# A whole stack image in memory, and the maximum split before it is transposed, in a flamingo-style attention stage

### Which function is being tuned?

```python
x = x + jnp.tanh(g_xattn[0]) * _L0_xattn_ref(_layernorm(x, axis=-1), ctx_1024, ctx_1024, mask, Wq, bq, Wk, bk, Wv, bv, Wo, bo)

def _L0_xattn_ref(Q, K, V, mask, Wq, bq, Wk, bk, Wv, bv, Wo, bo):
    q = _split_heads(Q @ Wq.T + bq)
    k = _split_heads(K @ Wk.T + bk)
    v = _split_heads(V @ Wv.T + bv)
    scores = jnp.einsum('bhqd,bhkd->bhqk', q, k) / np.sqrt(D_HEAD).astype(np.float32)
    scores = jnp.where(mask == 0, jnp.float32(-1000000000.0), scores)
    attn = jax.nn.softmax(scores, axis=-1)
    ctx = jnp.einsum('bhqk,bhkd->bhqd', attn, v)
    b, h, s, d = ctx.shape
    ctx = ctx.transpose(0, 2, 1, 3).reshape(b, s, h * d)
    return ctx @ Wo.T + bo
```

### What was edited?

The stack image now lies in memory whole, for all 64 pairs, with its constant rows (zeros, ones, mask) written once before the stage. Each projection is written to it in three transfers (one for each block of rows, of 128 KB), and read back in two (one for each head group, 51 rows of 4 KB), in place of one write and eight reads; the weights' rows are loaded in another order, so that a partition of `stg` holds what is contiguous in the image. The maximum is split in its high and low part by three VectorE operations ahead of its transposition; ScalarE alone moves the result out, and two transfers place it instead of four. VectorE's order of steps changes: the projection's low part and the first unit's maximum come before `normalise_out`, and the second unit's maximum and the split before `stats`.

```diff
@@ -220,33 +220,50 @@
...
+        constant = tmp("constant", [P, 4, NB * PT], BF16)
...
-        NL = 11
+        NL = 24
...
         def _(sp):
-            for i, w in enumerate((K.Wq0, K.Wk0, K.Wv0, K.Wo0)):
+            for i, (w, v) in enumerate(((K.Wq0, K.bq0), (K.Wk0, K.bk0))):
+                rows = w.rearrange("(b m t d) i -> m t d b i", m=DC, t=2, d=DH)
+                ends = v.rearrange("(b m t d) -> m t d b", m=DC, t=2, d=DH)
+                for m in range(DC):
+                    for tt in range(2):
+                        part_ = slice(64 * tt, 64 * tt + 64)
+                        sp.dma_start(raw[part_, i, m, :], rows[m, tt]).then_inc(w_loaded, 16)
+                        sp.dma_start(bias[part_, i, m:m + 1], ends[m, tt], allow_slow_non_contiguous=True
+                                     ).then_inc(w_loaded, 16)
+            for i, w in ((2, K.Wv0), (3, K.Wo0)):
                 sp.dma_start(raw[:, i], w.rearrange("(c p) d -> p c d", p=P)).then_inc(w_loaded, 16)
             sp.dma_start(wr[:, :, :], K.Wr.rearrange("(c p) e -> p c e", p=P)).then_inc(w_loaded, 16)
-            for t, v in ((bias[:, 0, :], K.bq0), (bias[:, 1, :], K.bk0), (bv[:, :], K.bv0)):
-                sp.dma_start(t, v.rearrange("(c p) -> p c", p=P), allow_slow_non_contiguous=True).then_inc(w_loaded, 16)
+            sp.dma_start(bv[:, :], K.bv0.rearrange("(c p) -> p c", p=P), allow_slow_non_contiguous=True
+                         ).then_inc(w_loaded, 16)
             sp.dma_start(bob[:, :], K.bo0.partition_broadcast(P)).then_inc(w_loaded, 16)
             sp.dma_start(part[:, :], K.mask_parts[0, :].partition_broadcast(P)).then_inc(w_loaded, 16)
             sp.dma_start(mraw[:, :], K.mask.rearrange("b x y s -> (b x y) s")).then_inc(w_loaded, 16)
-            sp.wait_ge(masks, 2)
-            sp.dma_start(K.mask_rows, maddb[:, :]).then_inc(kept, 16)
-            sp.wait_ge(zeroed_rows, 2)
-            sp.dma_start(K.zero_rows.rearrange("a (p c) -> (a p) c", p=P // 2), zb[:, :]).then_inc(kept, 16)
-            sp.wait_ge(kept, 32)
+            sp.dma_start(mpair[:, :], K.mask.rearrange("(j e) x y s -> j (e x y s)", e=2)).then_inc(w_loaded, 16)
+            image = K.stacked.rearrange("w j t r x -> w (j t) r x")
+            sp.wait_ge(rows_made, 2)
+            sp.dma_start(image[0, :, ROWS:ROWS + 2, :], constant[:, 0:2, :]).then_inc(kept, 16)
+            sp.dma_start(image[0, :, ROWS + 2:ROWS + 3, :], constant[:, 2:3, :]).then_inc(kept, 16)
+            sp.dma_start(image[1, :, ROWS:ROWS + 2, :], constant[:, 2:4, :]).then_inc(kept, 16)
+            sp.wait_ge(masks, 4)
+            for tt in range(2):
+                sp.dma_start(K.stacked[1, :, tt, ROWS + 2, :], mwide[:, :, :].rearrange("j b k -> j (b k)")
+                             ).then_inc(kept, 16)
+            sp.wait_ge(kept, 80)
...
-            for i, (stack, base) in enumerate(((qst, 32), (qst, 96), (kst, 32), (kst, 96))):
-                pool.wait_ge(preset, 5 + i)
-                pool.memset(stack[base:base + 32, :, :, :], 1.0).then_inc(preset, 1)
-            pool.wait_ge(preset, 9)
+            pool.memset(constant[:, 0:2, :], 0.0).then_inc(rows_made, 1)
+            pool.memset(constant[:, 2:4, :], 1.0).then_inc(rows_made, 1)
+            pool.wait_ge(preset, 5)
+            pool.wait_ge(rows_made, 2)
 
...
-            dve.tensor_copy(maddb[:, :], maddf[:, :]).then_inc(masks, 1)
+            dve.tensor_scalar(maddb[:, :], mpair[:, :], 0.0, part[0:n // 2, 0:1], ALU.is_equal, ALU.mult
+                              ).then_inc(masks, 1)
+            dve.wait_ge(masks, 2)
+            for half in range(2):
+                dve.tensor_copy(mwide[:, half * 4:half * 4 + 4, :],
+                                maddb[:, :].unsqueeze(1).broadcast_to([n // 2, 4, PT])).then_inc(masks, 1)
...
-    stg = sb("stg", [P, DC, 2, PT], BF16)
+    stg = sb("stg", [P, 2, DC, PT], BF16)
     pT = sb("pT", [P, 2, 2, NB // 2, P])
     negm = sb("negm", [P, 2, NB])
-    nm = sb("nm", [2 * NB, 2, P], BF16)
+    high = sb("high", [P, H], BF16)
+    parts = sb("parts", [P, 2, 2, NB])
+    nm = sb("nm", [2 * H, P], BF16)
...
-    QREADS, KREADS, NEGS = 8, 8, 4
-    READS = QREADS + KREADS
+    WRITES, READS, NEGS = 3, 4, 2
...
             def write_stage(s, which, at):
                 sp.wait_ge(sl, s + 4)
-                sp.dma_start(K.stacked[which, at.buf].rearrange("(m p) l k -> p m (l k)", p=P),
-                             stg[:, :, :, :].rearrange("p m l k -> p m (l k)")
-                             ).then_inc(wrote, 16)
+                for i, part in enumerate(((0, 0, 1), (0, 1, 0))[which]):
+                    to = K.stacked[which, bass.ds(at.pair, 1), :, i * DH:(i + 1) * DH, :]
+                    sp.dma_start(to.rearrange("o t d (b x) -> (o t) (d b) x", x=2 * PT),
+                                 stg[:, part].rearrange("p m k -> p (m k)")).then_inc(wrote, 16)
 
             def read_stack(s, which, at):
                 stack = (qst, kst)[which]
-                source = K.stacked[which, at.buf].rearrange("(b t d) l k -> l t d b k", t=2, d=DH)
-                sp.wait_ge(wrote, 16 * (s + 4))
+                sp.wait_ge(wrote, 16 * WRITES * (s + 4))
                 if not first(at.pair, 2):
                     sp.wait_ge(stmm, 4 * at.pair - 4)
                 for tt in range(2):
-                    base = 64 * tt
-                    for i, part in enumerate(((0, 0, 1), (0, 1, 0))[which]):
-                        sp.dma_start(stack[base + i * DH:base + (i + 1) * DH, at.buf, :, :], source[part, tt]
-                                     ).then_inc(stl[at.buf], 16)
-                    if which == 0:
-                        sp.dma_start(stack[base + ROWS:base + ROWS + 2, at.buf, :, :].rearrange("p b k -> p (b k)"),
-                                     K.zero_rows).then_inc(stl[at.buf], 16)
-                    else:
-                        sp.dma_start(stack[base + ROWS + 2:base + ROWS + 3, at.buf, :, :],
-                                     bass.AP(tensor=K.mask_rows.tensor, offset=at.b * P,
-                                             ap=[[0, 1], [0, NB], [1, PT]])).then_inc(stl[at.buf], 16)
+                    source = K.stacked[which, bass.ds(at.pair, 1), tt, :, :]
+                    sp.dma_start(stack[64 * tt:64 * tt + ROWS + 3, at.buf, :, :].rearrange("r b k -> r (b k)"),
+                                 source.rearrange("o r x -> (o r) x")).then_inc(stl[at.buf], 16)
 
...
             def place_max(at):
-                sp.wait_ge(nlo, at.b + 1)
+                sp.wait_ge(nms, at.b + 1)
                 for tt in range(2):
-                    for l in range(2):
-                        at_row = 64 * tt + ROWS + l
-                        sp.dma_start(qst[at_row:at_row + 1, at.buf, :, at.half * P:(at.half + 1) * P],
-                                     nm[tt * NB:(tt + 1) * NB, l, :]).then_inc(negd[at.half], 16)
+                    base = 64 * tt + ROWS
+                    sp.dma_start(qst[base:base + 2, at.buf, :, at.half * P:(at.half + 1) * P],
+                                 nm[tt * H:(tt + 1) * H, :]).then_inc(negd[at.half], 16)
 
...
             def turn_max(s, b):
-                pe.wait_ge(maxs, 2 * b + 2)
+                pe.wait_ge(nlo, 2 * b + 2)
                 if inside(s + AHEAD_TURN, n):
                     pe.wait_ge(xlo, s + AHEAD_TURN + 1)
                 else:
                     pe.wait_ge(vzs, s + 2)
-                pe.transpose(fbank[0:2 * NB, 0:P], negm[:, :, :].rearrange("p t b -> p (t b)"), K.ident[:, :]
+                pe.transpose(fbank[0:2 * H, 0:P], parts[:, :, :, :].rearrange("p t l b -> p (t l b)"), K.ident[:, :]
                              ).then_inc(ngm, 1)
 
...
-            def max_high(at):
+            def max_out(at):
                 act.wait_ge(ngm, at.b + 1)
                 if not first(at.b, 1):
                     act.wait_ge(negd[1 - at.half], 16 * NEGS * (at.pair if at.half == 0 else at.pair + 1))
-                act.activation(nm[:, 0, :], fbank[0:2 * NB, 0:P], ACT.Copy).then_inc(nhi, 1)
+                act.activation(nm[:, :], fbank[0:2 * H, 0:P], ACT.Copy).then_inc(nms, 1)
 
...
             def unit_max(b, u):
                 dve.wait_ge(smm, 2 * b + u + 1)
-                if u == 0 and not first(b, 1):
-                    dve.wait_ge(ngm, b)
...
-            def max_low(b):
+            def max_parts(b):
+                dve.wait_ge(maxs, 2 * b + 2)
+                dve.tensor_copy(high[:, :], negm[:, :, :].rearrange("p t b -> p (t b)")).then_inc(nhi, 1)
                 dve.wait_ge(nhi, b + 1)
-                dve.tensor_tensor(nm[:, 1, :], fbank[0:2 * NB, 0:P], nm[:, 0, :], ALU.subtract).then_inc(nlo, 1)
+                if not first(b, 1):
+                    dve.wait_ge(ngm, b)
+                spread = high[:, :].rearrange("p (t b) -> p t b", t=2)
+                dve.tensor_copy(parts[:, :, 0, :], spread).then_inc(nlo, 1)
```

(53 more changed lines are left out.)

### Where does the old version spend its time?

One profiled execution on the slowest core, in us unless ns is written; L12 is line 12 of the kernel. 1 busy time (PEld: TensorE's weight loads), 2 busy tenths in 40 slices (PEclk: granted clock), 3 DMA queues, 4 the chain that ended last, 5 costly groups with the idle time before them and its releaser, 6 DMA issues. The chain is left out here.

```text
span 4027.9 us, 92469 instructions
## 1 busy us (share of the span) xinstructions
PE 3246.0 (81%) x29909; PEld 2239.2 (56%) x29909; DVE 2196.6 (55%) x4819; ACT 1736.1 (43%) x3399; POOL 1064.0 (26%) x1857
## 2 busy tenths in 40 slices
PE   4777777777777777304999999997999798999998
PEld 3555555555555555203666666665666694555554
DVE  4666666666666666511333333333777335666665
ACT  2344444444444443263222222222554236777776
POOL 2111111111111111274110011101777712333333
PEclk8898988988989999557999999998999899999999
DMA  3222222222222222222111111111333450000000
GB/s 92 85 91 92 88 90 92 92 88 90 91 89 91 90 89 68 69 100 98 68 58 58 66 68 68 57 44 49 105 106 103 112 147 17 22 26 27 26 21 32
DMA packets 322301, 298.60 MB, mean 74 GB/s; under 512 B 47523, under 2 KB 299302, under 8 KB 322214
## 3 DMA queue, kind: packets, MB, share of 16 engines
q1 hardware_dynamic: 300358, 228.41, 18.3%
q0 software_dynamic: 16096, 48.25, 3.9%
q10 hardware_dynamic: 5760, 20.97, 1.3%
HBM read 187.20 MB, written 109.22 MB: 74 GB/s over the span
## 5 line engine op out<-in xcount | busy, mean ns | idle before, releaser
L1247 DVE SCALAR_TENSOR_TENSOR d_hT<-d_hb,d_hT 128x512 bf16<-128x512 f32 x320 | 219.7, 691 | 550.9 <-ACT d_hT L1217 550.9
L1168 PE MATMUL d_hb<-d_tT,d_w 128*128 128x512 bf16 x1920 | 462.9, 381 | 33.0 <-DVE d_hT L1247 30.3
L1180 PE MATMUL d_yb<-d_w,d_hT 128*128 128x256 bf16 x3840 | 458.5, 273 | 0.0
L622 ACT ACTIVATE a_pT<-a_st,a_maddT 128x1024 f32<-128x1024 f32 x256 | 285.1, 1114 | 356.5 <-PE a_st L497 356.5
L1217 ACT ACTIVATE d_hT<-d_hb 128x512 bf16<-128x512 f32 x320 | 190.7, 597 | 556.9 <-PE d_hb L1168 554.8
L1180 PEld LDWEIGHTS d_yb<-d_w,d_hT 128*128 128x128 bf16 x3840 | 375.3, 98 | 95.1
L497 PE MATMUL a_st<-a_qst,a_kst 50*128 50x128 bf16 x2048 | 115.4, 240 | 288.9 <-DMA a_qst<-a_nm 288.9
L706 DVE TENSOR_REDUCE a_negm<-a_s 128x8 f32<-128x1024 f32 x256 | 311.8, 1218 | 4.3 <-PE a_s L483 4.3
L1168 PEld LDWEIGHTS d_hb<-d_tT,d_w 128*128 128x128 bf16 x1920 | 185.0, 98 | 220.2 <-DVE d_hT L1247 49.5
L1998 DVE SCALAR_TENSOR_TENSOR h_hT<-h_hf,h_lnw,h_hT 128x512 bf16<-128x512 f32 x256 | 194.2, 760 | 198.7 <-ACT h_hT L1894 198.6
L1817 PE MATMUL h_bank<-h_xT,h_wf 128*128 128x512 bf16 x1024 | 265.3, 382 | 46.0 <-DVE h_xT L1994 45.8
(11 more groups left out here) (286 smaller groups left out, 6589.7 us busy)
## 6 DMA issues: line engine op xcount, KB each, us to landing
stacked<-a_stg SPq DMA_DIRECT2D x128, 256.0 KB, 2.2
a_qst<-stacked SPq DMA_DIRECT2D x384, 64.0 KB
a_kst<-stacked SPq DMA_DIRECT2D x384, 64.0 KB
d_rows<-disp SPq DMA_DIRECT2D x41, 512.0 KB, 3.2
disp<-a_zeros SPq DMA_DIRECT2D x128, 160.0 KB, 2.0
eout<-d_ys ACTq DMA_DIRECT2D x40, 512.0 KB
xres<-x SPq DMA_DIRECT2D x128, 128.0 KB, 2.1
a_cin<-ctx SPq DMA_DIRECT2D x128, 128.0 KB, 2.1
```

The costliest lines, as they stand in the source:

```text
L622: act.activation(pT[:, u].rearrange("p t i k -> p (t i k)"), stbank[:, :], ACT.Exp, bias=maddT[:, bass.ds(b, 1)]).then_inc(exps, 1)
L1168: mm = pe.matmul(bank[:, 0:G], w1[:, ep, wp, c * FF + f * P:c * FF + (f + 1) * P], tT[:, tp, c, :], start=k == 0, stop=k == 5)
L1180: mm = pe.matmul(yb[s][:, 0:D], hT[:, f % RING, hp, s * P:(s + 1) * P], w2[:, ep, wp, f * D:(f + 1) * D], start=f == 0 and hp == 0 and wp ...
L1247: dve.scalar_tensor_tensor(hT[:, f % RING, 1, :], hb[f % 2][:, 0:G], 0.0, hT[:, f % RING, 0, :], ALU.max, ALU.subtract).then_inc(hl, 1)
```

### How long did it take before?

| what | value |
|---|---|
| time of the profiled execution | 4029.57 us |
| its span | 4027.9 us |
| TensorE matmul / VectorE / ScalarE busy, whole span | 81% / 55% / 43% |
| stretch 500 to 1300 us (attention): TensorE, VectorE, ScalarE busy of 800 us | 608.01, 543.12, 332.96 us |
| mean granted clock and DMA share in that stretch | 0.91, 0.29 |
| SyncE issues of one slot in that stretch | 1 stage write, 8 reads, 3 loads, 4 of the maximum |
| first attention load is issued at | 27.83 us |
| VectorE copy of 128x8 f32 (L743) | 0.15 us |
| 12 projection matmuls at the start (38.91 us) / in a steady slot (815.83 us) | 2.74 us / 1.47 us |

### What did the forecast say?

The prediction took VectorE's own round to bound the attention stage at 11.9 to 12.0 us a slot instead of 12.2. Sum: 4030 - 30 (128 slots) + 5 (start) = 4005 us, 8 times in 10 between 3925 and 4090.

### What happened to the run time?

New time over old: 1.1687, so slower.

The kernel after takes 4713.33 us (median of 4 runs, 4707.49 to 4714.3) against 4031.8 us before (4025.02 to 4039.59): the ratio is 1.1687, with a 95% interval of 1.1663 to 1.171. All of it is in the attention stage: its last reciprocal starts at 2321.7 us in the profiled execution, against 1634.2 us before, 687.5 us later, and the whole span is 684.7 us longer. From the first reciprocal to the last a slot takes 17.3 us on average instead of 12.2 (5.1 x 127 = 646 us), and the first one starts 42 us later (125.6 against 83.9 us).

A forecast was written before the change was run, and what follows sets the result against it.

The forecast's parts named there:

- The step of the prediction that failed: SyncE's stage issues: nine become five, so the loads, which held the subtraction for 0.5 us, no longer stand in the way.
- The first loop, over the maxima: TensorE waits for maxima rows, then VectorE's reciprocal for the product: over 2 us shorter, so the wait should vanish.
- VectorE's own round: Reciprocal, maxima, low parts, through projection to next reciprocal: 11.5 us + 0.7 - 0.3, so 11.9 to 12.0 us a slot.
- The three new operations: On VectorE, with two dependences, 0.15 us for each operation and gap: 0.7 us added ahead of the input's low part.
- the way to the other side: Low TensorE clock on the projection, 2.74 us instead of 1.47, in half the slots: 81 us, 4086 us; slower overall 0.35.
- one gap of about 1.9 us: TensorE's idle time ahead of output product and projection; 2.35 us had dropped the clock, so whether this would was open.
- the later first load: At the stage's start, 13 more loads at 0.47 us and 3 MB of constant rows, partly hidden: 5 us lost.

### Why was the prediction wrong?

**The forecast and what came.** I forecast a small gain, 4005 us (3925 to 4090), and the kernel took 4713.33 us, 17% more than before. Spread over 128 slots the loss is 5.3 us each.

**The main cause: narrow transfers.** The new stage writes and reads run on about 2 and 3 of the 16 DMA engines, and what else needs those engines queues behind them. While only writes of 128 KB were under way, whose target has an outer dimension of 2, the mean DMA share was 0.14 (2 of 16 is 0.125; 48 GB/s), and during a read of 51 rows 0.19 (3 of 16; 74 GB/s). With reads of 48 rows in place of 51 it reached 0.58 and 209 GB/s. With the writes cut in six pieces with an outer dimension of 64, and nothing else changed, the kernel took 4261.29 us. With the reads cut in 48 and 3 rows alone it took 4489.46 us, and with both 4085.45 us. So 628 of the 682 us came from how five transfers a slot were cut: not from their bytes, the larger image in memory or the packets' sizes, which all stayed. For the reads it is the shape alone, since the large one only went from 204 to 192 KB; a write was also halved to 64 KB, and that its size mattered beside its shape was not ruled out by a run. Worked out as an estimate, the first engine had 384/2 + 408/3 + 416/16 = 354 KB to move in a slot (writes, reads, loads), about 15 us at 24 GB/s, in a slot of 17.6 us.

**The step of the prediction that failed.** I costed transfers by their issue on SyncE, where nine stage issues became five, and concluded that the loads and reads would no longer stand in the way. I never asked how the new access patterns spread, though both outer dimensions, 2 and 51, could be read in the diff. The issue did get shorter (two placements took 1.39 us against 2.75 us for four), but it was the landing that counted: the turned scores started 5.3 us after the last issue instead of 1.1 us, and SyncE stood 7.8 us a slot waiting for its own writes. The placement of 2 rows was small but had to pass behind the reads: with the reads alone recut it was 1.2 us again. The first loop, over the maxima, which I said would give up its wait, came back with a wait of 3.8 us a slot in place of 2.2. The 160 KB transfer of zeros (`disp<-a_zeros`) shows the queueing best, since it is unchanged: 2.0 us from issue to landing before, 7.0 us after, 6.9 us with only the writes cut smaller and 2.4 us with only the reads cut.

**The loop over VectorE.** I had said that the loop over the maxima would stop holding the slot (12.2 us before), and that VectorE's own round (reciprocal, maxima, projection, next reciprocal) would then set 11.9 to 12.0 us. Put alone into the kernel before, the maximum's part did stop nearly all waits for placed maxima (6.6 us in 800 us, against 145.9 us), but the kernel took 4072.7 us, 1% more than before, and not less. The three new operations cost about what I gave them (0.17 us each, with their gaps 0.6 to 0.7 us), so the operations were not the fault.

**The clock, which I named as the way to the other side, at 81 us, and gave too little weight.** In that kernel TensorE stood idle for 1.11 us before the weighing and 1.46 us before the transposition of the maxima, after which its granted clock was 0.50 over the projection (2.77 us instead of 1.47, median product 421 ns against 273 ns before). That projection stands on VectorE's round. With 18 unread products a slot put into the two gaps, the granted clock was 1.00 in the whole stretch of 800 us and the kernel took 3929.41 us, 143 us less although it did more; a slot took 11.5 us, less than the 11.9 to 12.0 forecast for this loop. In the kernel before, the low clock fell on the weighing, and each projection product took 273 ns. I had counted one gap of about 1.9 us in half of the slots; it was two gaps, and the median projection product was slow, so the loss fell in more than half of the slots. The Trainium skill, page "TensorE: Matmul & The Clock Gate", section "Part 1: The HAM clock gate (the "warmup" mystery)", says the clock depends on how busy the engine has been of late; the trace agrees, 0.50 after the gaps and 1.00 when they are filled.

**What adds up.** 682 us = 628 us of narrow transfers + 39 us of the maximum's part at the low clock (4072.7 against 4033.68 us for the kernel before, measured beside it) + about 15 us of other things. The split is not strict, since the 39 us were measured with the old transfers. Of the 15 us the later first load is 7.0 us (issued at 34.84 us instead of 27.83 us; I had said 5). The rest was not taken apart. The narrow transfers also lengthened the filling of the pipeline: the first reciprocal starts 42 us later than before, and 9 us later with both kinds of transfer recut. With the transfers recut and TensorE kept busy the whole change took 3993.81 us, in slots of 11.9 us, near the 4005 us and the 11.9 to 12.0 us forecast. That is luck in part: the maximum's part alone with the same added products had slots of 11.5 us, and with the six writes and four reads the turned scores wait again for the placed maxima (94.8 us in 800 us, against 38.9). Why they do was not tested. The added products were not tried in the kernel before, which also runs at a mean granted clock of 0.91 in this stretch, so their gain is not to be counted as a merit of the change.

### What carries over to other kernels?

Before counting issues and bytes, read the outer dimension of each side of a new transfer: here 2 and 51 rows had the DMA share of 2 and 3 engines of 16, where 48 rows reached 0.58, and an unchanged 160 KB transfer issued behind them landed after 7.0 us instead of 2.0. The cure can be more transfers, not fewer: six writes and four reads a projection beat three and two by 628 us. And when a wait is taken out of a loop, look where TensorE's idle time goes: in front of products on the critical loop it can cost twice, once as a gap and once as the low clock after it (143 us here).

### What did the runs show of the hardware that was not expected?

- As an estimate, with 2 and 3 engines at work, a DMA engine moved about 24 GB/s in these transfers, whether it wrote packets of 1 KB (0.14 share, 48 GB/s) or read rows of 4 KB (0.19 share, 74 GB/s).
- Issuing itself took longer behind narrow reads: three writes took 4.30 and 4.95 us to issue in the kernel after (one of them up to 3.35 us, the median 0.61 us), and 2.18 us with only the reads cut in 48 and 3 rows.
- Two idle gaps of 1.11 and 1.46 us, with products between them, were followed by a granted clock of 0.50 for 2.8 us, and gaps of 1.11 and 1.35 us in the next slot were not; with 18 unread products of 128x256 a slot it was 1.00 through 800 us, which saved 143 us / 128 = 1.1 us a slot.
